# A bias row added by TensorE as a product of ones, instead of by GpSimd on the residual rows

## What was changed

The bias is no longer added on GpSimd. A tile `bias_parts` of 64 partitions holds the high part of the bias in row 0, its low part in row 32 and zeros elsewhere. One more product per segment, of a tile of ones (64 x 128) with these rows, accumulates the bias in the segment's PSUM bank. VectorE's sum waits for the load of x where it waited for GpSimd's addition. The two tiles are made once, at the start.

```diff
-        bias_rows = sb("bias_rows", [P, O])
+        bias_words = sb("bias_words", [N, O])
+        bias_parts = sb("bias_parts", [N, O], F32R)
+        ones = sb("ones", [N, P])
+        ones_r = sb("ones_r", [N, P], F32R)
...
-            sp.dma_start(bias_rows[:], bass.AP(b_base.tensor, 0, [[0, P], [1, O]])).then_inc(bias_in, 16)
+            sp.wait_ge(bias_zeroed, 2)
+            for row in (0, 32):
+                sp.dma_start(bias_words[row:row + 1, :], bass.AP(b_base.tensor, 0, [[O, 1], [1, O]])).then_inc(bias_in, 16)
...
+            pool.memset(bias_words[:], 0.0).then_inc(bias_zeroed, 1)
+            pool.memset(ones[:], 1.0).then_inc(bias_zeroed, 1)
-            def add_bias(i, j, loads):
-                pool.wait_ge(x_loaded[j], loads)
-                pool.tensor_tensor(x_slot(j), x_slot(j), bias_rows[:], ALU.add).then_inc(x_biased, 1)
...
-            pool.wait_ge(bias_in, 16)
-            add_bias(0, 0, 16)
...
-                    add_bias(i + 1, (j + 1) % UNROLL, loads)
...
+            act.wait_ge(bias_in, 32)
+            act.activation(bias_parts[:], bias_words[:], ACT.Copy).then_inc(bias_hi_ready, 1)
+            act.activation(ones_r[:], ones[:], ACT.Copy).then_inc(bias_ready, 1)
...
                 if n == 0:
-                    dve.wait_ge(x_biased, i + 1)
+                    dve.wait_ge(x_loaded[j], loads)
...
+            dve.wait_ge(bias_hi_ready, 1)
+            dve.tensor_tensor(bias_parts[32:33, :], bias_words[32:33, :], bias_parts[32:33, :].bitcast(F32),
+                              ALU.subtract).then_inc(bias_ready, 1)
...
                 for n, (h, w) in enumerate(((hwt_hi, b2_hi), (hwt_hi, b2_lo), (hwt_lo, b2_hi))):
-                    mm = pe.matmul(ps_base[s][:, 0:b - a], h[:], w[:, a:b], start=False, stop=(n == 2),
-                                   skip_group_check=True)
+                    pe.matmul(ps_base[s][:, 0:b - a], h[:], w[:, a:b], start=False, stop=False, skip_group_check=True)
+                mm = pe.matmul(ps_base[s][:, 0:b - a], ones_r[:], bias_parts[:, a:b], start=False, stop=True,
+                               skip_group_check=True)
                 mm.then_inc(lora_done, 1)
...
+                    pe.wait_ge(bias_ready, 2)
```

More of the change, by code:

```diff
@@ L200, in s4d_lora_ffn @@
         stored = [sem(f"stored{i}") for i in range(UNROLL)]
-        x_biased = sem("x_biased")
+        bias_zeroed = sem("bias_zeroed")
+        bias_hi_ready = sem("bias_hi_ready")
+        bias_ready = sem("bias_ready")
         u_hi_ready = sem("u_hi_ready")
@@ L453, in head @@
                     low_y(pool, i + 1, j + 1, 1)
-                    loads = 16 * (H // UNROLL) if t is None else 16 * t + 16 + 16 * ((j + 1) // UNROLL)
-                    add_bias(i + 1, (j + 1) % UNROLL, loads)
                 if i_left(i, 2):
@@ L768, in split_hw, with sum_out @@
                                   ALU.subtract).then_inc(hwt_lo_ready, 1)
-            def sum_out(i, j, n):
+            def sum_out(i, j, n, loads):
                 s = SEGS[n]
                 if n == 0:
-                    dve.wait_ge(x_biased, i + 1)
+                    dve.wait_ge(x_loaded[j], loads)
                 dve.wait_ge(lora_done, 3 * i + n + 1)
@@ L912, in head @@
                     state_step(i + 2, j + 2, 2)
-                sum_out(i, j, 0)
-                sum_out(i, j, 1)
-                sum_out(i, j, 2)
+                loads = 16 * (H // UNROLL) if t is None else 16 * t + 16
+                for n in range(3):
+                    sum_out(i, j, n, loads)
             with dve.Fori(0, H // UNROLL - 1) as t:
```

## What the kernel has to compute

```python
u_m = x * mask
y = (irfft(rfft(u_m, 2 * L) * rfft(kernel, 2 * L))[..., :L] + u_m * D[:, None]) * mask
base = y @ W_base.T + b_base                # b_base: 1024 values, the same for every row
logits = y @ W_router.T                     # 8 experts, the best 2 weighted by softmax
lora = einsum(einsum(y, A), w, B) * 2
out = x + base + lora
```

## The kernel as it stood

| | before |
|---|---|
| time, median of 3 runs | 1244.97 us (1244.8 to 1245.41) |
| the profiled execution's own time | 1245.25 us |
| its span | 1243.1 us |
| TensorE products busy | 1185.4 us, 95% of the span, 6496 instructions |
| VectorE busy | 815.8 us, 66% |
| ScalarE busy | 639.1 us, 51% |
| GpSimd busy | 545.9 us, 44%, 506 instructions |
| chain of work that ended last | TensorE 88%, VectorE 6%, ScalarE 1%, GpSimd 1% |
| granted TensorE clock | 1.0 of full speed |

### Its profile

One profiled execution on the slowest core, in us unless ns is written; L12 is line 12 of the kernel. 1 busy time (PEld: TensorE's weight loads), 2 busy tenths in 40 slices (PEclk: granted clock), 3 DMA queues, 4 the chain that ended last, 5 costly groups with the idle time before them and its releaser, 6 DMA issues.

```text
span 1243.1 us, 22693 instructions
## 1 busy us (share of the span) xinstructions
PE 1185.4 (95%) x6496; PEld 1129.0 (91%) x6496; DVE 815.8 (66%) x2413; ACT 639.1 (51%) x1533; POOL 545.9 (44%) x506
## 2 busy tenths in 40 slices
PE   1599999999999999999999999999999999999998
PEld 0599999999999999999999999999999999999998
DVE  8766667566676666667576676666667576666663
ACT  5564645445464554645455464554645455463450
POOL 1563633535354353633535354353534535354331
PEclk9999999999999999999999999999999999999999
DMA  5433323424323333323423323332323423323310
GB/s 200 172 93 105 114 82 116 131 76 123 118 77 114 123 99 95 118 87 108 131 81 118 118 84 106 123 106 89 121 90 102 131 88 111 118 92 99 123 38 34
DMA packets 65714, 132.16 MB, mean 106 GB/s; under 512 B 6436, under 2 KB 39972, under 8 KB 65700
## 3 DMA queue, kind: packets, MB, share of 16 engines
q1 hardware_dynamic: 65700, 132.00, 33.3%
HBM read 89.80 MB, written 42.17 MB: 106 GB/s over the span
## 4 chain that ended last, share of the span: by engine, by line
PE 88%; DVE 6%; issue 2%; ACT 1%; POOL 1%; DMA 1%; DVEq 0%; ACTq 0%
PE ps_base L959 61%; PE ps_y L945 7%; PE ps_y L952 6%; PE ps_u L935 6%; PE ps_base L971 6%; DVE k_full L692 2%; POOL w_lo L436 1%; PE ps_h L977 1%; PE ps_h L966 1%; ACT ps_y L508 1%; DVE state L730 1%; DVE slots L776 1%; PE ps_h L927 0%; DVE state L722 0%; DVE k_split L696 0%
## 5 line engine op out<-in xcount | busy, mean ns | idle before, releaser
L959 PE MATMUL ps_base<-w_hi,y_hi 128*128 128x388 f32 (+1 forms) x1536 | 531.5, 346 | 12.8 <-DVE slots L776 12.8
L959 PE MATMUL ps_base<-w_lo,y_hi 128*128 128x388 f32 (+1 forms) x1536 | 520.9, 339 | 0.0
L959 PE MATMUL ps_base<-w_hi,y_lo 128*128 128x388 f32 (+1 forms) x1536 | 520.3, 339 | 0.0
L959 PEld LDWEIGHTS ps_base<-w_hi,y_hi 128*128 128x128 f32 x1536 | 289.2, 188 | 27.7 <-issue 23.5
L272 POOL TENSOR_TENSOR s_lo<-state,s_hi 128x512 fp32r<-128x512 f32 x127 | 165.3, 1302 | 303.9 <-ACT s_hi L513 301.6
L959 PEld LDWEIGHTS ps_base<-w_lo,y_hi 128*128 128x128 f32 x1536 | 289.2, 188 | 0.0
L959 PEld LDWEIGHTS ps_base<-w_hi,y_lo 128*128 128x128 f32 x1536 | 288.8, 188 | 0.0
L278 POOL TENSOR_TENSOR y_lo<-ym,y_hi 128x512 fp32r<-128x512 f32 x64 | 82.5, 1289 | 316.7 <-ACT y_hi L529 316.7
L507 ACT ACTIVATE ps_y<-state,tab 64x128 f32<-64x128 f32 x384 | 139.8, 364 | 136.9 <-DVE state L730 133.2
L730 DVE TENSOR_TENSOR state<-state,ps_y 128x128 f32<-128x128 f32 x384 | 110.2, 287 | 152.0 <-ACT ps_y L508 149.9
L529 ACT ACTIVATE y_hi<-ym 128x512 fp32r<-128x512 f32 x128 | 78.8, 632 | 153.4 <-DVE ym L735 153.4
(11 more groups left out here) (132 smaller groups left out, 1576.5 us busy)
## 6 DMA issues: line engine op xcount, KB each, us to landing
xt_slot<-in_xt_dram SPq DMA_DIRECT2D x64, 512.0 KB, 3.9
slots<-in_x_dram SPq DMA_DIRECT2D x64, 512.0 KB, 3.4
out_dram<-slots SPq DMA_DIRECT2D x63, 512.0 KB, 2.9
tab_dram<-comb SPq DMA_DIRECT2D x64, 129.5 KB, 2.4
toep<-k_dram SPq DMA_DIRECT2D x64, 128.0 KB, 3.2
tab<-tab_dram SPq DMA_DIRECT2D x63, 129.5 KB, 3.3
slots<-in_w_all_dram SPq DMA_DIRECT2D x8, 580.0 KB, 5.5
ym<-in_b_dram SPq DMA_DIRECT2D x1, 512.0 KB, 9.1
```

Source lines behind the costliest of these rows:

```text
L959: mm = pe.matmul(ps_base[s][:, 0:SEG[s + 1] - SEG[s]], y[:, j % 2, c, :], w[:, c, SEG[s]:SEG[s + 1]], start=(c == 0 and n == 0), stop=(c = ...
```

## Measured

Run time went up by 6.9%.

The changed kernel takes 1331.62 us (median; 1330.69 to 1332.58) against 1245.19 us for the kernel before: the ratio is 1.0694, with a 95% interval of 1.0675 to 1.0712. It is 86 us slower where about 18 us was forecast.

The account below looks back on a forecast made before the run. The prediction took TensorE to bound the kernel over almost its whole length. It summed 1244.97 + 30 (added products) - 12.8 (waits gone) + 0.5 (start) = 1262.7 us, predicting 1263 us with a range of 1257 to 1274 us.

Parts of the forecast that it names:

- TensorE bounds the kernel: Whole run: TensorE is busy for 95% of the span, so anything added to its stream lengthens the run unless filling a hole.
- The columns of the three products: TensorE, each head: added products cost 0.18 + 0.18 + 0.11 = 0.47 us, +30 us over 64 heads.
- A product's price is the distance between starts: TensorE within a head: a product costs 0.11 us on 248 columns and 0.18 us on 388.
- the 64 rows save nothing: Added products on TensorE: contracting 64 rows instead of 128 should save nothing, as the same columns are streamed.
- a risk, at 0.05 us per product: Changes between 128-row and 64-row products may open gaps: 0.05 us more on each of 192 would be 10 us.
- The strongest rival: 64-row products hide behind neighbours, cost almost nothing; with waits gone, 1233 us; chance of faster by over 0.2% is 3%.
- One of GpSimd's additions holds VectorE up: Third head of four: VectorE's 2x2 sum takes 2.00 us beside a GpSimd addition, then TensorE idles 0.86 us.
- size of 12.8 us for the 15 waits: TensorE's waits before the next head make up 12.8 us; nearly all expected back without GpSimd's additions.
- The start costs 0.5 us: Kernel start: one more VectorE operation on the bias, ScalarE copies and GpSimd memsets, mostly in idle time, +0.5 us.

## Looking back

### Why the prediction missed: right in direction, but 72 us for changes of row count stood in no term of its sum

The main cause of the measured slowdown is the change of row count on TensorE. The added product contracts 64 rows and stands between products of 128 rows. At each change from 128 to 64 rows or back, the weight load that otherwise runs one product ahead starts only with its own product, and TensorE loses 0.19 us, as a mean over both directions. With 6 changes per head and 64 heads this is 71.6 us: the changed kernel takes 1331.6 us, and the same kernel with the four bias tiles made 128 partitions high (the added rows of the bias are zeros) takes 1260.05 us. The whole ledger, from four kernels:

| from the kernel before | us | shown by |
|---|---|---|
| GpSimd's additions removed, bias tiles made at the start | -16 | 1245.5 to 1229.5 us, the changed kernel without its products |
| columns of 192 added products | +30.6 | 1229.5 to 1260.05 us, products with 128 rows |
| 384 changes between 128 and 64 rows | +71.6 | 1260.05 to 1331.6 us, products with 64 rows |

The steps of the prediction:

- TensorE bounds the kernel, and what is added to its stream lengthens the run: right. In the changed kernel TensorE makes up 95% of the chain of work that ended last.
- The columns of the three products cost 0.47 us per head, 30 us in all: right. The products with 128 rows cost 30.6 us, and a second 64-row product behind the first in each segment cost 30.6 us again (1331.6 to 1362.2 us).
- "A product's price is the distance between starts", taken from rows of 128-row products and applied to one of 64 rows among them: this is the step that failed. That the 64 rows save nothing is true, but they cost: 71.6 us over 192 products is 0.37 us each on top of the columns. The prediction's sum put the gaps of such a change at nothing; it named them as a risk, at 0.05 us per product, without a row that gave the size. It is the number of changes that counts: with two 64-row products put next to each other, four changes per head instead of six, the kernel took 1306.0 us, 25.6 us less, with every product kept. Both products of such a pair had the same weights; a pair with different weights was not run.
- The strongest rival, that 64-row products hide behind their neighbours and cost almost nothing, was the opposite of what happened.
- One of GpSimd's additions holds VectorE up, and TensorE behind it: right. A VectorE sum on 2x2 elements, in every fourth head, went from 2.00 us to 0.14 us, and TensorE's waits for VectorE's sums from PSUM are gone. The prediction's size of 12.8 us for the 15 waits was too small: 16 us came back in the kernel with neither the additions nor the products. The profile counts idle time from the modelled end of a product, while undisturbed products start before the one ahead has ended. By starts each wait had cost 1.10 us, 16.5 us for the 15, and not 0.86 us.
- The start costs 0.5 us: it was 0.4 us in this execution, where TensorE began the convolution of the second head at 62.23 us, against 61.85 us before. In the four variants it began between 62.88 and 63.74 us, 1.0 to 1.9 us later than before; what sets this spread is open, and it is small beside the 72 us.

A warning of the right order stood in the trace before. Once in four heads a product of 2 weight columns stands among those of 128 (`sum_k`), and it shows the same pattern, though there the rows stay at 128. Products and weight loads of the kernel before, in order of time:

```profile
623.31 0.34 PE L935 MATMUL ps_u<-u_hi,g_lo 128*128 128x384 f32 x1
623.58 0.09 PEld L977 LDWEIGHTS ps_h<-comb,parity 128*2 128x2 f32 x2 [0.25 <-issue]
623.58 0.59 PE L977 MATMUL ps_h<-comb,parity 128*2 128x256 f32 x2
624.10 0.19 PEld L959 LDWEIGHTS ps_base<-w_hi,y_hi 128*128 128x128 f32 x1 [0.44 <-issue]
624.10 0.45 PE L959 MATMUL ps_base<-w_hi,y_hi 128*128 128x388 f32 x1
624.21 0.19 PEld L959 LDWEIGHTS ps_base<-w_lo,y_hi 128*128 128x128 f32 x1
624.39 0.34 PE L959 MATMUL ps_base<-w_lo,y_hi 128*128 128x388 f32 x1
```

Its load starts with its own product, 0.27 us behind the start before; the next 128-row load waits for its own product too, and 0.29 us pass from that product to the one behind. In the changed kernel a 64-row product of 388 columns has 0.27 and 0.28 us at these two places. In between, the two parts of 256 columns take 0.52 us, where by the 0.11 us of 248 columns they would take 0.23 us. An estimate from these rows is 0.09 + 0.29 + 0.11 = 0.49 us lost around the whole product, or 94 us for 192 of them; the added products lost 0.37 us each. This product also is of plain float32 factors and not of fp32r ones, so its rows give the order of the price and not the price. The shape column (128\*2, later 64\*128) marks both.

The Trainium skill says of this, in "TensorEngine Tiling (Array Packing)", section "Key Properties", that mode switching requires a drain of TensorE, where a mode is the split of the array into tiles by rows and columns. The traces agree as far as they show it: at each change the next weight load holds back, and 0.19 us are lost on average; the emptying itself is in no row. For VectorE and GpSimd the Trainium skill's "SBUF — State Buffer", section "SBUF: two separate sides", describes one port pair that is an exclusive lock, held for a whole instruction; a VectorE operation with two SBUF inputs contends for it with a GpSimd operation that reads SBUF. The trace of the kernel before agrees: the 2x2 sum started at 626.11 us and ended at 628.11 us, just behind the GpSimd addition, which ended at 628.09 us.

### What to carry to other kernels

In this stream of 128-row products, one of 64 rows was dearer than one padded to 128 with zeros: 0.37 us each beyond its columns. Give an extra product the row count of its neighbours, or put the smaller ones side by side, because the price was per change and not per product. Other row counts than 64 and 128 were not run. Look in the shape column of the trace for any product that already differs from its neighbours, take it as a warning, and estimate the price from the starts around it, the product behind it included. Price a wait of TensorE by the distance of starts against an undisturbed place, and not by the idle time alone.

### What the runs showed of the hardware that was not expected

- A change between 128 and 64 rows costs 0.186 us on average (71.6 us over 384 changes; 25.6 us over the 128 taken out is 0.20 us): about half ahead of the first product with the new row count, and half between it and the next. A second 64-row product behind the first, with the same weights, adds only its columns, whether it writes the same bank or another.
- These gaps hardly show as idle time. TensorE's busy time was 1210.5 us (96%) with added products of 128 rows and 1283.4 us (97%) with 64, so the 72 us lost are counted as busy: a recorded length of 0.34 us on 388 columns is longer than the usual distance of 0.18 us, and grows to 0.44 us where the load is late. The share of the weight loads shows it better: 91% before, 92% with 128 rows, 87% with 64.
- A VectorE instruction on 2x2 elements with two SBUF inputs took 2.00 us beside a GpSimd addition on 128x1024 elements, and 0.14 us without it.
